# Own tokens first: normalising, turning and multiplying a core's own tokens ahead of the others in an attention and expert layer on 8 cores

## The chip, the cores and the metric

The kernel runs on 8 NeuronCores of one Trainium2 chip. The metric is the device time in microseconds of the slowest core. No core talks to another: cores 0 to 3 share batch 0, cores 4 to 7 batch 1, and each computes the output of 256 tokens (its **own tokens**), for which it needs keys and values of all 1024 tokens of its batch.

## The reference, cut to what matters

```
x:  [2, 1024, 128]
xn = layernorm(x)                                # no affine part
s  = attention(xn)                               # 16 heads of 8, causal, with biases, output projection
probs = softmax(xn @ Wr); top 2 of 8 experts, weights renormalised -> combine[token, expert]
f  = sum_e combine[:, e] * ((relu(xn @ Wg[e]) * (xn @ Wu[e])) @ Wd[e])        # DFF = 256
y  = x + s * silu(f)
```

The attention mask hides exactly the keys with j > i.

## The kernel before, in words

The 1024 tokens of a batch are 8 blocks of 128. A core owns 32 tokens of each block (every fourth), and the host puts them first inside their block: `OWN` = 32, `TOK` = 8 x 32 = 256. Everything is written with one instruction list per engine and explicit semaphores; there is no loop that the hardware runs. Four hand-written orders fix the order of the work: `PE_ORDER` (TensorE), `DVE_ORDER` (VectorE), `ACT_ORDER` (ScalarE), `POOL_ORDER` (GpSimd). An engine executes its list in order, so a wait holds back everything behind it. SyncE issues the transfers in its own fixed order.

The steps and their names:

- Load: `x_sb` in two halves of four blocks (L329, L331), `keys_sb` between them, then `values_sb`, the gate weights `w_g` (four transfers of two experts), the up weights `w_u` (four), half of the down weights `w_d`.
- Layernorm in the same two halves: `statistics`, `variance` (VectorE, L550, L555), `root` (ScalarE, logarithm and exponential, L439, L441), `refine` (three small steps, L563 to L567), `normalise` (L572). ScalarE first loads its table and fills ones into `rows` (L430).
- T0, T1: TensorE turns each half (four 128x128 transposes, L796); ScalarE copies it to `xn_t` (L447); VectorE picks the own tokens into `own_t` (L586).
- K0, K1 (keys, L801), Q (query, L819), L (router logits, L815), V0, V1 (values, L809).
- high, rest, mid, low: keys and query are cut into three bf16 parts (`terms`) by ScalarE (L457), VectorE (L683), ScalarE (L465), VectorE (L690). GpSimd copies some of them. SyncE spreads them to `rows` (L342), for heads pair by pair; the first transfers are waited for by the first score product.
- `step`: the router's top-2 on VectorE in 20 small steps. C turns its result (L843), S0 to S3 spread it over partitions (L852), and GpSimd multiplies it into the own tokens (`weighed`, L412).
- G0 to G7, U0 to U7 (L831), D0 to D7 (L862): gate, up and down products of the experts. ScalarE evicts G and U, GpSimd multiplies them (`hid`, L423).
- For each of four head groups g: A g.0 to A g.5 are scores of 64 queries by up to 512 keys, only for their maxima (L882, mask L890), reduced by VectorE (L697; L701 for the last group, one bank at a time). m g cuts the maxima in parts (L707 to L712), M g turns them (L898), SyncE places them in `rows` (L371). B g.0 to B g.4 compute the scores again with the maxima subtracted (L913, mask L924, L928), ScalarE takes the exponential (L515), P g.u multiply by values (L945), W and R normalise (L960, L740).
- The end: silu, the output projection (L972), x + s * g (L753, L754), and two transfers out (L376).

`keep_warm` (L760) issues products that nobody reads: `WARMING` = 72 at the start, `WARM_AT_END` = 9 at each of three places near the end. PSUM has eight banks; `banks_of` gives each step a bank, and `free` makes TensorE wait until the last user of that bank was read.

## Time and profile before

| | us |
|---|---|
| median of 3 runs | 81.77 (81.33 to 82.08) |
| the profiled execution | 81.85 |
| span of its slowest core (core 2) | 79.8 |
| spans of the eight cores | 77.4 to 79.8 |
| TensorE busy on core 2 | 69.4 (87%) |
| VectorE | 50.0 (63%) |
| ScalarE | 44.4 (56%) |
| GpSimd | 23.4 (29%) |

The span runs from the first to the last instruction of a core; the time of the execution has some us around it. A page of the profile is of the slowest core, but each core has a trace of its own, and their times can be laid side by side. PE is TensorE, DVE VectorE, ACT ScalarE, POOL GpSimd, SP SyncE; PEclk is the TensorE clock that was granted (1.00 is 2.4 GHz, 0.50 is 1.2 GHz). PEld is its weight load. In a table by stretch the columns are the stretch, its length, then busy us (x instructions) of PE, PEld, DVE, ACT and POOL, then PEclk, the busy share of the DMA engines and GB/s; of one tile or line alone only the engines that work on it stand there.

### The profile page before, as it was taken

The page shows a single profiled execution, that of the slowest core. Times are in us where ns is not written, and L with a number is a line of the kernel's source. Part 1 is how long each engine was busy: PE and PEld are TensorE (multiplying, and loading weights), DVE is VectorE, ACT ScalarE, POOL GpSimd, SP SyncE. Part 2 cuts the span into 40 slices and gives each one's busy share as a digit, 9 for nine tenths or more (in the row PEclk, how much of TensorE's full clock was granted, in tenths as well). Part 3 has the DMA queues.
Part 4 walks back from the last instruction along what each step waited for, and adds up shares of the span by engine and source line. Part 5 has one row for each costly group of instructions (what it writes and reads, how often), then busy time and mean ns, then how long its engine had stood idle before and what let it go on. Part 6 is the DMA issues. An engine that isn't in the chain of part 4 may idle for free.

```text
span 79.8 us, 2155 instructions; the slowest of 8 cores (77.4 to 79.8 us)
## 1 busy us (share of the span) xinstructions
PE 69.4 (87%) x879; PEld 46.6 (58%) x879; DVE 50.0 (63%) x137; ACT 44.4 (56%) x68; POOL 23.4 (29%) x35
## 2 busy tenths in 40 slices
PE   0997059999999999999996899998999999999950
PEld 0996044968964547557553654834555576656840
DVE  5155971479849858976799974657656900049560
ACT  6990222396957745420523305059879699997200
POOL 5970000325121467798397514200000000000000
PEclk9999995799999999999999999999999999999999
DMA  1799998600719898894000000000000000000002
GB/s 12 198 206 124 341 280 294 273 4 0 119 29 138 135 216 227 198 158 139 0 0 0 0 8 0 3 0 0 8 4 2 2 8 3 8 0 0 8 0 66
DMA packets 3649, 6.41 MB, mean 80 GB/s; under 512 B 456, under 2 KB 1528, under 8 KB 3640
## 3 DMA queue, kind: packets, MB, share of 16 engines
...
q8 instruction: 7, 0.11, 0.6%
q14 instruction: 2, 0.02, 0.1%
...
## 4 chain that ended last, share of the span: by engine, by line
PE 61%; DVE 21%; DMA 9%; issue 2%; ACT 2%; SPq 2%; DVEq 0%
PE ps L831 17%; PE ps L862 9%; PE ps L882 7%; PE ps L945 7%; DMA x_sb<-x 7%; DVE mx L701 6%; PE ps L913 4%; PE ps L801 3%; DVE mx L697 3%; DVE xn L572 3%; PE ps L809 2%; DMA rows<-m_turned 2%; PE ps L898 2%; PE ps L852 2%; PE ps L960 1%
## 5 line engine op out<-in xcount | busy, mean ns | idle before, releaser
L697 DVE TENSOR_REDUCE mx<-ps 128x2 f32<-128x1024 f32 (+1 forms) x18 | 18.4, 1045 | 6.0 <-PE ps L890 4.4
L515 ACT ACTIVATE probs<-ps 128x896 f32<-128x896 f32 (+1 forms) x20 | 17.8, 934 | 4.2 <-PE ps L924 3.9
L423 POOL TENSOR_TENSOR hid<-gate,up_sb 128x256 f32<-128x256 f32 x16 | 11.2, 725 | 7.5 <-ACT up_sb L476 7.5
L945 PE MATMUL ps<-probs,v_all 128*9 128x256 f32 (+7 forms) x256 | 11.1, 287 | 0.1
L882 PE MATMUL ps<-rows 64*64 64x512 bf16 (+2 forms) x96 | 8.9, 363 | 1.4 <-DVE mx L697 1.0
L476 ACT ACTIVATE up_sb<-ps 128x512 f32<-128x512 f32 x8 | 4.6, 592 | 9.5 <-PE ps L831 9.5
L760 PE MATMUL ps<-ident_h 128*128 128x128 bf16 x99 | 7.6, 244 | 1.9 <-POOL ident L385 1.9
L701 DVE TENSOR_REDUCE mx<-ps 128x1 f32<-128x512 f32 (+1 forms) x12 | 6.7, 597 | 3.8 <-PE ps L890 2.8
L831 PE MATMUL ps<-weighed,w_u 128*128 128x256 f32 x32 | 8.5, 398 | 0.0
L862 PE MATMUL ps<-hid,w_d 128*128 128x256 f32 x32 | 8.5, 398 | 0.0
L760 PEld LDWEIGHTS ps<-ident_h 128*128 128x128 bf16 x99 | 7.2, 111 | 2.0 <-POOL ident L385 1.9
L831 PE MATMUL ps<-own_t,w_g 128*128 128x256 f32 x32 | 8.2, 394 | 0.0
L913 PE MATMUL ps<-rows 64*128 64x256 bf16 (+15 forms) x128 | 7.4, 225 | 0.3 <-DMA rows<-m_turned 0.2
L882 PEld LDWEIGHTS ps<-rows 64*64 64x64 bf16 x96 | 2.7, 103 | 7.7 <-DVE mx L697 3.1
L831 PEld LDWEIGHTS ps<-own_t,w_g 128*128 128x128 f32 x32 | 6.0, 198 | 1.5 <-issue 0.5
L831 PEld LDWEIGHTS ps<-weighed,w_u 128*128 128x128 f32 x32 | 5.6, 189 | 1.9 <-issue 1.2
L945 PEld LDWEIGHTS ps<-probs,v_all 128*9 128x9 f32 x256 | 5.2, 90 | 2.4 <-issue 0.4
L862 PEld LDWEIGHTS ps<-hid,w_d 128*128 128x128 f32 x32 | 5.6, 189 | 1.5 <-issue 0.9
L913 PEld LDWEIGHTS ps<-rows 64*128 64x128 bf16 (+1 forms) x128 | 3.6, 94 | 4.8 <-issue 2.2
L469 ACT ACTIVATE gate<-ps 128x512 f32<-128x512 f32 x8 | 4.6, 593 | 3.0 <-PE ps L831 2.9
L412 POOL TENSOR_TENSOR weighed<-spread_sb,own_t 128x512 f32<-128x512 f32 x4 | 5.0, 1265 | 4.2 <-ACT spread_sb L490 4.2
L740 DVE RECIPROCAL inverse<-ps 128x8 f32<-128x8 f32 (+1 forms) x3 | 0.7, 225 | 7.3 <-PE ps L960 7.3
...
## 6 DMA issues: line engine op xcount, KB each, us to landing
...
```

Of the source, the lines that this page charges most:

```text
L412: nc.gpsimd.tensor_tensor(weighed[:, 2 * j:2 * j + 2, :], spread_sb[:, j, :].rearrange("p (e t) -> p e t", e=2), own.unsqueeze(1).to_broad ...
L423: nc.gpsimd.tensor_tensor(hid[:, e, half], gate[:, e, half], up_sb[:, (n - 1) % 3, half], ALU.mult)\
L469: nc.scalar.activation(gate[:, e, :], ps[:, BANKS[what][0], :], ACT.Relu).then_inc(relu_done, 1)
L515: nc.scalar.activation(probs[:, n % PROBS, :, 0:cols], ps[:, bank:bank + 2, 0:cols], ACT.Exp, scale=SCALE).then_inc(exp_done, 1)
L697: nc.vector.tensor_reduce(mx[:, g % 2, piece, :, pb], ps[:, bank:bank + 2, 0:keys], X, ALU.max, negate=True).then_inc(a_used, 1)
L701: nc.vector.tensor_reduce(mx[:, g % 2, piece, r, pb:pb + 1], ps[:, BANKS[what][r], 0:keys], X, ALU.max, negate=True).then_inc(a_used, 1)
L760: nc.tensor.matmul(ps[:, bank, 0:P], ident_h[:, :], ident_h[:, :], start=True, stop=True)
L831: last = nc.tensor.matmul(ps[:, bank, c * TOK:(c + 1) * TOK], weights[:, e, c * P:(c + 1) * P], moving, start=True, stop=True)
L862: last = nc.tensor.matmul(ps[:, bank, 0:TOK], w_d[:, e, c, :], hid[:, e, c * TOK:(c + 1) * TOK], start=(what == downs[0] and c == 0), stop ...
L882: last = nc.tensor.matmul(ps[64 * h:64 * (h + 1), BANKS[what][r], 0:keys], rows[side, 2 * g + h, 64 * pb:64 * (pb + 1)], rows[side, 2 * g ...
L913: nc.tensor.matmul(ps[:, bank + r, start:start + width(kb)], rows[side, 2 * g + h, TOK + kb * P:TOK + (kb + 1) * P], rows[side, 2 * g + h, ...
L945: last = nc.tensor.matmul(ps[head * SLOT:head * SLOT + VW, bank, first + kb * OWN:first + TOK], v_all[:, kb, g * G + head, :], probs[:, (n ...
```

## The change

The host orders a batch's tokens anew: first all 256 own tokens (two blocks of 128), then the other 768 (six blocks). They load in three parts, of 2, 3 and 3 blocks. The first part is normalised and turned by itself (T0, two transposes), and one copy by ScalarE makes `own_t`. Router, query and gate products wait for that alone. The other two parts are turned as T1 and T2; the last three blocks are normalised by ScalarE (scale and a `shift` that VectorE computes), the three before them by VectorE. ScalarE writes T1 and T2 with a stride into `xn_t`, GpSimd copies the own tokens there for the values' products, and each key product is two (own tokens from `own_t`, others from `xn_t`). `values_in` loads behind the second gate transfer. The four orders are new. The mask product of a B unit with two key blocks is one matmul instead of two. `WARMING` becomes 44 and `WARM_AT_END` 5. The second half of the output is stored from ScalarE's queue.

```
+PARTS = (slice(0, 2), slice(2, 5), slice(5, 8))
+REST = P - OWN
...
-WARMING, WARM_AT_END = 72, 9
+WARMING, WARM_AT_END = 44, 5
...
-B_UNITS = ((0,), (1,), (2, 7), (3, 6), (4, 5))
+B_UNITS = ((0,), (1,), (7, 2), (6, 3), (5, 4))
...
 PE_ORDER = """
-    T0 T1 K0 L G7 Q K1 G6 G5 G0 V1 V0 G1 G2 A0.0 C A0.1 S0 A0.2 G3 S2 S1 A0.3 G4 A0.4 U0 A0.5 S3 A1.0 U1 U2 A1.1
-    M0 D0 A1.2 D1 A1.3 U3 U6 A1.4 A1.5 U4 A2.0 D2 A2.1 U5 B0.0 A2.2 D3 D4 A2.3 M1 U7 A2.4 D5 A2.5 O D6 D7 A3.0
-    P0.0 B0.1 A3.1 B0.2 B0.3 P0.1 A3.2 B0.4 P0.2 B1.0 A3.3 B1.1 P0.3 B1.2 M2 A3.4 P0.4 B1.3 A3.5 B1.4 P1.0 P1.1
-    B2.0 B2.1 P1.2 M3 P1.3 B2.2 P1.4 P2.0 B2.3 P2.1 B2.4 P2.2 B3.0 P2.3 B3.1 P2.4 B3.2 P3.0 R1 B3.3 P3.1 B3.4
-    P3.2 P3.3 P3.4 R2 R3""".split()
+    T0 Q L G2 T1 T2 G5 K0 G4 K1 V0 C G1 V1 G7 G3 S0 A0.0 A0.1 G0 A0.2 S3 U1 A0.3 S1 A0.4 U0 A0.5 S2 A1.0 G6 A1.1
+    U3 U2 A1.2 D0 A1.3 U5 A1.4 M0 D1 A1.5 U4 A2.0 U7 A2.1 A2.2 U6 D2 D3 A2.3 D4 A2.4 D5 A2.5 B0.0 O D6 D7 A3.0
+    M1 P0.0 B0.1 A3.1 M2 B0.2 B0.3 P0.1 A3.2 B0.4 P0.2 B1.0 A3.3 B1.1 P0.3 B1.2 A3.4 P0.4 B1.3 A3.5 B1.4 B2.0
+    P1.0 P1.1 B2.1 M3 B2.2 P1.2 B2.3 P1.3 P1.4 B2.4 P2.0 P2.1 B3.0 P2.2 P2.3 B3.1 P2.4 B3.2 P3.0 B3.3 R1 B3.4
+    P3.1 P3.2 P3.3 P3.4 R2 R3""".split()
 DVE_ORDER = """
-    step step rest0 step step step step restq step step low0 lowq step step step step step step rest1 step step
-    step step step low1 A0.0 A0.1 A0.2 A0.3 A0.4 A0.5 m0 A1.0 A1.1 A1.2 A1.3 A1.4 A1.5 m1 A2.0 A2.1 A2.2 A2.3
-    A2.4 A2.5 o A3.0 m2 A3.1 A3.2 A3.3 A3.4 A3.5 m3 z1 R1 z2 z3 R2 R3""".split()
+    step step step step step step step step step step step step restq step step step step rest0 step step lowq
+    step low0 rest1 low1 A0.0 A0.1 A0.2 A0.3 A0.4 A0.5 m0 A1.0 A1.1 A1.2 A1.3 A1.4 A1.5 A2.0 A2.1 A2.2 m1 A2.3
+    A2.4 A2.5 o m2 A3.0 A3.1 A3.2 A3.3 z1 A3.4 A3.5 m3 z2 R1 z3 R2 R3""".split()
 ACT_ORDER = """
-    high0 G7 highq mid0 midq G6 e high1 G0 G5 V1 mid1 V0 G1 C G2 S0 G3 S2 S1 G4 U0 S3 U1 M0 U2 U6 U3 U4 B0.0 U5
-    U7 M1 Z B0.1 B0.2 B0.3 B0.4 B1.0 B1.1 M2 B1.2 B1.3 B1.4 B2.0 M3 B2.1 B2.2 B2.3 B2.4 B3.0 W1 B3.1 B3.2 B3.3
+    e highq G5 high0 midq G2 mid0 high1 C G4 mid1 V0 V1 G1 G7 S0 G3 G0 S3 U1 S1 S2 U0 G6 U2 U3 U5 U4 M0 U6 U7
+    B0.0 Z M1 B0.1 M2 B0.2 B0.3 B0.4 B1.0 B1.1 B1.2 B1.3 B1.4 B2.0 B2.1 M3 B2.2 B2.3 B2.4 B3.0 W1 B3.1 B3.2 B3.3
     B3.4 W2 W3""".split()
 POOL_ORDER = """
-    h0 d0 dq hq h1 d1 S0 S1 H0 H1 S3 S2 H2 H3 H4 H6 H5 H7""".split()
+    dq hq h0 d0 h1 d1 S0 S1 S3 H0 S2 H1 H3 H2 H4 H5 H6 H7""".split()
 
...
+        def natural(i):
+
+
+            return xn_t[:, chunk(i)].rearrange("p (k s) -> p k s", s=P)
...
-            sp.dma_start(x_sb[:, 0:HB, :], x[:, 0:HB, :]).then_inc(x_loaded[0], 16)
+            def tokens(i):
+                sp.dma_start(x_sb[:, PARTS[i], :], x[:, PARTS[i], :]).then_inc(x_loaded[i], 16)
+
+            tokens(0)
             sp.dma_start(keys_sb[:, :], keys_in).then_inc(keys_loaded, 16)
-            sp.dma_start(x_sb[:, HB:, :], x[:, HB:, :]).then_inc(x_loaded[1], 16)
-            sp.dma_start(values_sb[:, :], values_in).then_inc(values_loaded, 16)
+            tokens(1)
+            tokens(2)
...
             for i in range(4):
                 two(w_gate, gates_loaded, w_g, i)
+                if i == 1:
+                    sp.dma_start(values_sb[:, :], values_in).then_inc(values_loaded, 16)
...
-            for t in range(TILES):
-                sp.wait_ge(o_ready, t + 1)
-                sp.dma_start(out[:, t * P:(t + 1) * P], o_sb[:, t * P:(t + 1) * P]).then_inc(stored, 16)
+            sp.wait_ge(o_ready, 1)
+            sp.dma_start(out[:, 0:P], o_sb[:, 0:P]).then_inc(stored, 16)
...
+            pool.wait_ge(own_ready, 1)
+            nc.gpsimd.tensor_copy(xn_t[:, :].rearrange("p (k s) -> p k s", s=P)[:, :, 0:OWN],
+                                  own_t[:, :].rearrange("p (k u) -> p k u", u=OWN)).then_inc(own_placed, 1)
...
+            root(0, PARTS[0])
+            act.wait_ge(xn_turned, 1)
+            nc.scalar.activation(own_t[:, :], ps[:, 0, 0:TOK], ACT.Copy).then_inc(own_ready, 1)
+            root(1, slice(2, 8))
+            act.wait_ge(shift_ready, 1)
+            for k in range(5, 8):
+                last = nc.scalar.activation(xn[:, k, :], x_sb[:, k, :], ACT.Identity, scale=stat[:, 3, k:k + 1],
+                                            bias=shift[:, k:k + 1])
+            last.then_inc(xn_shifted, 1)
             for i in range(2):
-                act.wait_ge(xn_turned, i + 1)
-                nc.scalar.activation(xn_t[:, chunk(i)], ps[:, i, :], ACT.Copy).then_inc(xnt_ready, 1)
+                act.wait_ge(xn_turned, i + 2)
+                nc.scalar.activation(natural(i)[:, :, OWN:P],
+                                     ps[:, 1 - i, 0:HB * REST].rearrange("p (k v) -> p k v", v=REST),
+                                     ACT.Copy).then_inc(xnt_ready, 1)
...
+            act.wait_ge(o_ready, 2)
+            nc.scalar.dma_start(out[:, P:2 * P], o_sb[:, P:2 * P]).then_inc(stored, 16)
...
             statistics(0)
             variance(0)
             statistics(1)
-            refine(0)
+            refine(0, PARTS[0])
+            normalise(0)
             variance(1)
-            normalise(0)
-            refine(1)
+            statistics(2)
+            variance(2)
+            refine(1, slice(2, 8))
+            nc.vector.scalar_tensor_tensor(out=shift[:, 5:8], in0=mv[:, 5:8, 0], scalar=-1.0, in1=stat[:, 3, 5:8],
+                                           op0=ALU.mult, op1=ALU.mult).then_inc(shift_ready, 1)
             normalise(1)
-            for i in range(2):
-                dve.wait_ge(xnt_ready, i + 1)
-                nc.vector.tensor_copy(own_t[:, i * P:(i + 1) * P].rearrange("p (k u) -> p k u", u=OWN),
-                                      xn_t[:, chunk(i)].rearrange("p (k s) -> p k s", s=P)[:, :, 0:OWN])\
-                  .then_inc(own_ready, 1)
...
                 if kind == "T":
                     i = at[0]
-                    pe.wait_ge(xn_ready, i + 1)
-                    for k in range(HB):
-                        last = nc.tensor.transpose(ps[:, bank, k * P:(k + 1) * P], xn[:, i * HB + k, :], ident[:, :])
+                    if i == 2:
+                        pe.wait_ge(own_ready, 1)
+                        pe.wait_ge(xn_shifted, 1)
+                    else:
+                        pe.wait_ge(xn_ready, i + 1)
+                    for n, k in enumerate(range(8)[PARTS[i]]):
+                        last = nc.tensor.transpose(ps[:, bank, n * P:(n + 1) * P], xn[:, k, :], ident[:, :])
                     last.then_inc(xn_turned, 1)
                 elif kind == "K":
+                    c = at[0]
                     pe.wait_ge(keys_loaded, 16)
-                    pe.wait_ge(xnt_ready, at[0] + 1)
-                    nc.tensor.matmul(ps[:, bank, :], w_k, xn_t[:, chunk(at[0])], start=True, stop=True)\
+                    pe.wait_ge(own_ready, 1)
+                    pe.wait_ge(xnt_ready, c + 1)
+                    into = ps[:, bank, :].rearrange("p (k s) -> p k s", s=P)
+                    nc.tensor.matmul(into[:, :, 0:OWN], w_k, own_t[:, c * P:(c + 1) * P], start=True, stop=True)
+                    nc.tensor.matmul(into[:, :, OWN:P], w_k, natural(c)[:, :, OWN:P], start=True, stop=True)\
                       .then_inc(k_done, 1)
                 elif kind == "V":
                     i = at[0]
                     pe.wait_ge(values_loaded, 16)
-                    pe.wait_ge(xnt_ready, i + 1)
+                    pe.wait_ge(own_placed, 1)
+                    pe.wait_ge(xnt_ready, 2 if i == 1 or bank == 0 else 1)
                     for k in range(HB):
                         first = (i * HB + k) * P
                         last = nc.tensor.matmul(ps[:, bank, k * E:(k + 1) * E], xn_t[:, first:first + P], w_v,
                                                 start=True, stop=True)
                     last.then_inc(v_done, 1)
                 elif kind == "L":
-                    pe.wait_ge(own_ready, 2)
+                    pe.wait_ge(own_ready, 1)
                     for t in range(TILES):
                         last = nc.tensor.matmul(LOGITS[:, t * EXPERTS:(t + 1) * EXPERTS], own[:, t * P:(t + 1) * P],
                                                 w_router, start=True, stop=True)
                     last.then_inc(logits_done, 1)
                 elif kind == "Q":
+                    pe.wait_ge(keys_loaded, 16)
+                    pe.wait_ge(own_ready, 1)
                     nc.tensor.matmul(Q_AT, w_q, own, start=True, stop=True).then_inc(q_done, 1)
...
+                        pe.wait_ge(own_ready, 1)
...
                             diagonal, many = diagonal[:, :, 0:OWN], many.to_broadcast([64, 2, OWN])
-                            last = nc.tensor.matmul(diagonal, hidden[side, 0:P], many, start=False, stop=True)
                         else:
-                            for n in range(2):
-                                first = n * width(kbs[0])
-                                last = nc.tensor.matmul(diagonal[:, :, first:first + OWN], hidden[side, 0:P],
-                                                        many.to_broadcast([64, 2, OWN]), start=False, stop=(n == 1))
+                            w = width(kbs[0])
+                            diagonal = diagonal[:, :, 0:2 * w].rearrange("p h (n w) -> p h n w", n=2)[:, :, :, 0:OWN]
+                            many = many.unsqueeze(1).to_broadcast([64, 2, 2, OWN])
+                        last = nc.tensor.matmul(diagonal, hidden[side, 0:P], many, start=False, stop=True)
...
+        by_block = x[batch][tokens].reshape(BLOCKS, P, E)
+        order = np.concatenate([by_block[:, :OWN].reshape(-1, E), by_block[:, OWN:].reshape(-1, E)])
+        in_maps.append({"x": np.ascontiguousarray(order.reshape(BLOCKS, P, E).transpose(1, 0, 2)),
```

## Rows read from the trace of the kernel before

**Rows 1.** All cores' spans: core, us from first to last instruction, granted clock.

```profile
core 0: 78.4 us, clock 1.000
...
core 2: 79.8 us, clock 0.979
...
core 6: 77.4 us, clock 0.991
```

**Rows 2.** TensorE at A0.0, cores 2, 0, 6: start, us, operation [idle before <-releaser].

```profile
23.31 0.30 PE L882 MATMUL ps<-rows 64*64 64x256 bf16 x4
...
21.94 0.30 PE L882 MATMUL ps<-rows 64*64 64x256 bf16 x4 [1.05 <-DMA rows<-terms]
...
20.93 0.30 PE L882 MATMUL ps<-rows 64*64 64x256 bf16 x4
```

**Rows 3.** Core 2 by stretch: busy us of engines, granted clock, DMA, GB/s.

```profile
12.00:14.00 2.00, 2.00 (x6) 0.92 (x5) 0.23 (x1) 0.60 (x1) 0.00 (x0) 0.50 0.89 300
60.00:70.00 10.00, 9.71 (x260) 6.16 (x248) 3.00 (x10) 9.36 (x13) 0.00 (x0) 1.00 0.02 5
```

**Rows 4.** Core 2, timelines of ScalarE, VectorE and TensorE in the head.

```profile
2.04 3.61 ACT L430 ACTIVATE rows<-warm 16x4096 f32<-16x4096 f32 x1
...
14.28 0.69 ACT L457 ACTIVATE terms<-ps,keys_sb 128x512 bf16<-128x512 f32 x1 [1.18 <-PE ps L801]
...
6.95 0.87 DVE L550 BATCH_NORM_STATS2 bn<-x_sb 128x6 f32<-128x128 f32 x4 [1.77 <-DMA x_sb<-x]
...
8.44 0.38 DVE L555 BATCH_NORM_AGGREGATE mv<-bn 128x2 f32<-128x6 f32 x4
...
10.32 1.11 DVE L572 TENSOR_SCALAR xn<-x_sb,mv,stat 128x128 f32<-128x128 f32 x4
...
13.14 0.23 DVE L586 COPY own_t<-xn_t 128x128 f32<-128x128 f32 x1 [1.57 <-ACT xn_t L447]
...
9.88 0.66 PE L796 MATMUL ps<-ident,xn 128*128 128x128 f32 x4 [2.38 <-DVE xn L572]
```

**Rows 5.** Core 2, the four gate transfers: issue to landing in us.

```profile
DMA to landing us min/median/max: 6.8/7.1/7.5
```

**Rows 6.** Core 2, chain of work that ended last: start, us, engine, line, count.

```profile
16.42 0.86 PE ps L801 x2
...
19.87 1.78 PE ps L809 x16
...
24.45 0.37 PE ps L852 x2
...
25.16 1.06 PE ps L831 x4
...
74.06 0.50 PE ps L760 x9
```

**Rows 7.** SyncE's spread transfers on cores 2 and 0: durations, first and last start.

```profile
L342 SPq DMA_DIRECT2D rows<-terms x10: 571/598/2082, 18.9 to 31.7; - x10
...
L342 SPq DMA_DIRECT2D rows<-terms x10: 572/602/1945, 16.4 to 29.0; - x10
```

**Rows 8.** Core 2: VectorE in m0 and m1, GpSimd beside, TensorE at A2.2.

```profile
31.74 0.18 DVE L708 CAST m_parts<-top 128x8 bf16<-128x8 f32 x1
...
40.76 0.67 DVE L708 CAST m_parts<-top 128x8 bf16<-128x8 f32 x1
...
39.30 4.14 POOL L423 TENSOR_TENSOR hid<-gate,up_sb 128x256 f32<-128x256 f32 x6 [1.62 <-ACT up_sb L476]
...
44.12 0.41 PE L882 MATMUL ps<-rows 64*64 64x512 bf16 x4 [1.01 <-DVE mx L697]
```

**Rows 9.** Core 2, ScalarE's waits from 52 to 74 us: us, times, longest.

```profile
ACT probs L515 <- PE ps L924: 1.2, 2, 0.6
```

**Rows 10.** Warming products alone, 6 to 7 us, core 2 and then core 6.

```profile
6.00:7.00 1.00, 1.00 (x22) 1.00 (x20) 1.00 0.87 126
...
6.00:7.00 1.00, 1.00 (x12) 1.00 (x10) 1.00 0.70 106
```

More of the change, by code:

```diff
@@ L96, in banks_of @@
 def banks_of():
[L99 removed]
+    banks = {"T0": (0,), "T1": (1,), "T2": (0,), "K0": (2,), "K1": (3,), "V0": (1,), "V1": (0,), "L": (6,), "Q": (7,)}
     early, small = 0, 0
@@ L160, in build @@
         stat = sb("stat", [P, 4, BLOCKS])
+        shift = sb("shift", [P, BLOCKS])
         warm = sb("warm", [P, 4])
@@ L198, in build @@
         o_sb = sb("o_sb", [P, TOK])
-        x_loaded = [sem(f"x_loaded{i}") for i in range(2)]
+        x_loaded = [sem(f"x_loaded{i}") for i in range(3)]
         keys_loaded = sem("keys_loaded")
@@ L227, in build @@
         own_ready = sem("own_ready")
+        own_placed = sem("own_placed")
+        shift_ready = sem("shift_ready")
+        xn_shifted = sem("xn_shifted")
         k_done = sem("k_done")
@@ L432, in _, with root @@
                                  ACT.Copy).then_inc(low_ones_ready, 1)
-            def root(i):
-                at = slice(i * HB, (i + 1) * HB)
-                act.wait_ge(var_ready, i + 1)
-                nc.scalar.activation(logs[:, at], mv[:, at, 1], ACT.Ln, bias=warm[:, 3:4]).then_inc(act_step, 1)
+            def root(i, tiles):
+                act.wait_ge(var_ready, 2 * i + 1)
+                nc.scalar.activation(logs[:, tiles], mv[:, tiles, 1], ACT.Ln, bias=warm[:, 3:4]).then_inc(act_step, 1)
                 act.wait_ge(act_step, i + 1)
-                nc.scalar.activation(stat[:, 0, at], logs[:, at], ACT.Exp, scale=-0.5).then_inc(root_ready, 1)
-            root(0)
-            root(1)
+                nc.scalar.activation(stat[:, 0, tiles], logs[:, tiles], ACT.Exp, scale=-0.5).then_inc(root_ready, 1)
+            root(0, PARTS[0])
[7 more added lines that the diff above has]
+            last.then_inc(xn_shifted, 1)
             for i in range(2):
-                act.wait_ge(xn_turned, i + 1)
-                nc.scalar.activation(xn_t[:, chunk(i)], ps[:, i, :], ACT.Copy).then_inc(xnt_ready, 1)
+                act.wait_ge(xn_turned, i + 2)
+                nc.scalar.activation(natural(i)[:, :, OWN:P],
+                                     ps[:, 1 - i, 0:HB * REST].rearrange("p (k v) -> p k v", v=REST),
+                                     ACT.Copy).then_inc(xnt_ready, 1)
             act.wait_ge(keys_loaded, 16)
@@ L548, in statistics @@
                 dve.wait_ge(x_loaded[i], 16)
-                for k in range(i * HB, (i + 1) * HB):
+                for k in range(8)[PARTS[i]]:
                     last = nc.vector.bn_stats(bn[:, k, :], x_sb[:, k, :])
@@ L553, in variance, with refine @@
             def variance(i):
-                for k in range(i * HB, (i + 1) * HB):
+                for k in range(8)[PARTS[i]]:
                     last = nc.vector.bn_aggr(mv[:, k, :], bn[:, k, :])
                 last.then_inc(var_ready, 1)
-            def refine(i):
-                at = slice(i * HB, (i + 1) * HB)
+            def refine(i, at):
                 dve.wait_ge(root_ready, i + 1)
@@ L570, in normalise @@
             def normalise(i):
-                for k in range(i * HB, (i + 1) * HB):
+                for k in range(8)[PARTS[i]]:
                     last = nc.vector.tensor_scalar(xn[:, k, :], x_sb[:, k, :], mv[:, k, 0:1], stat[:, 3, k:k + 1],
```

2 lines of the change are left out of this document (removed).

## The prediction, made before the result

> **What bounds the kernel now.** I read the spans of all cores first. The time is that of the slowest of eight, and here it is core 2 with 79.8 us, core 0 with 78.4, core 6 with 77.4 [rows 1]. Then I looked for the place where they part, and the timeline of TensorE shows it: the first score product A0.0 starts at 23.31 us on core 2, 21.94 on core 0, 20.93 on core 6 [rows 2]. Span less that start is 56.49, 56.46, 56.47. So everything from A0.0 on takes 56.5 us on every core, and the kernel is two sums: the **head** up to A0.0, where cores differ, and the **tail** of 56.5 us. The execution took 81.85 us, 2.05 more than its span; it stands 0.08 above the median of the runs.
>
> The head is ended by three things. Core 6 is limited by TensorE's own queue of work. Core 0 had done that work and waited 1.05 us for the spread transfers of the terms. Core 2 lost time to the clock: TensorE had idled 2.38 us ahead of its first transposes, and between 12 and 14 us it ran at a granted clock of 0.50, the level of 1.2 GHz, though busy all the time [rows 3, 4].
>
> The tail is TensorE's from A0.0 to about 52 us (one idle stretch of 1.01 us lies in it, see (b)), and from 60 to 70 us TensorE is busy for 9.71 us of 10 and ScalarE for 9.36: both nearly full [rows 3].
>
> **The head, part by part.** Before, the own tokens are complete at 13.14 + 0.23 = 13.37 us [rows 4]. After, ScalarE still has to end its fill of ones at 2.04 + 3.61 = 5.65 us before the first root. Log and exponential are two small instructions, 0.5 us by estimate, so the root is there at 6.2. Refining took what lies between the end of the statistics, 6.95 + 0.87, and 8.44: 0.6 us. Two normalisations take 2 x 1.11/4 = 0.55 [rows 4]. T0 starts at about 7.4, ends 0.33 later (half of 0.66), and one copy by ScalarE follows: own tokens ready at 8.3, 5 us earlier.
>
> Only router, query and one gate product (G2) can use that. The rest still waits for the other tokens. All of x lies in the box by 6.95 us on core 2 now [rows 4]; the bytes up to there are the same in three parts, so the last part is there at 6.9 again. Then VectorE: statistics of three blocks 0.65 and 0.28 to gather them, root 0.55, refining 0.6, the new shift 0.2, three normalisations 0.83: 6.9 + 3.1 = 10.0, or 10.7 where the first group's steps still stand ahead of it. The last three blocks go through ScalarE beside this, hidden. Before, the last normalisation ended at 10.32 + 1.11 = 11.43 on core 2.
>
> Here stands the first new wait. G2 is ahead of T1 and T2 in TensorE's queue, and it needs the second gate transfer. That is issued in the same place as before, at about 3.1 us, and gate transfers land 6.8 to 7.5 us after issue on core 2 [rows 5]: 9.9 to 10.6, less some 0.5 us because the values' 146 KB now stand behind it (at the 300 GB/s of the first row of [rows 3]). I take 10.1, as other cores can be later, so G2 ends at 10.1 + 1.06 = 11.2 and T1 begins at 11.3. Queued behind it are T1, T2, G5 and K0, and all of keys and values waits with them.
>
> From 11.3 on TensorE is full: T1 and T2 1.0; K0 and K1 2 x 0.86; V0 and V1 1.78; S0 0.37, C 0.2 (the like of it, smaller; estimate); five gates (G5, G4, G1, G7, G3) 5 x 1.06 = 5.3 [rows 6]. That is 10.4 us, so TensorE reaches A0.0 at **21.7**.
>
> The other input of A0.0 is the spread. K0 ends at 11.3 + 1.0 + 1.06 + 0.86 = 14.2. Then high, rest, mid and low follow one another; the first took 0.69 us [rows 4] and I take all four alike, 2.8. So SyncE issues at 17.1. Before, it issued at 16.4 on core 0, and A0.0 began 5.5 us later; on core 2 it issued at 18.9 and was there within 4.4, without a wait [rows 2, 7]. So A0.0 starts between 21.5 and 22.6. The slowest core decides, and I take the late landing: **22.6**, against 23.31. The copy by GpSimd into the keys' array (128x256) is beside all this; only V waits for it, over 6 us later. Fewer warming products cost nothing by themselves; they end at about 6.6 at the latest and T0 comes at 7.4, a shorter gap, and the long gap of core 2 is filled with router, query and G2. I count the clock's dip as gone.
>
> **The tail, part by part,** from 56.5 us.
> (a) C and S0 now lie ahead of A0.0. TensorE is the bound behind it, so -0.2 - 0.37 = **-0.6** [rows 6].
> (b) The maxima step m1 sits between A1.5 and A2.0 on VectorE. Its five small operations ran beside GpSimd's products (4.14 us dense from 39.30) and took 0.67 us each; A2.2 then waited 1.01 us for a bank [rows 8]. Moved behind A2.2, with U6, D2, D3 (3.2 us) on TensorE ahead of A2.3, it is hidden even at that pace: -1.0. But m0 ran its copies at 0.18 us, in a pause of GpSimd [rows 8]. After, GpSimd gets S1, S3, H0, S2, H1 closer together, and by my schedule is busy from about 7.5 us after A0.0, just where m0 falls. At 0.67 it would end 2 us later, with A1.0's reduction behind it, and A1.2 has about 1.3 us to spare: a stall of 0.7. Net **-0.3**; bounds -1.0 and +0.3.
> The Trainium skill, SBUF — State Buffer, section "SBUF: two separate sides", speaks against the new order here: the port pair that VectorE and GpSimd share is "an exclusive lock, not a bandwidth split", and the loser waits for the other's whole instruction. By that rule m0 pays in full and the term is -0.3; without it the term would be -1.0. The slow m1 beside GpSimd agrees with it.
> (c) In the last third m2 no longer stands between the reductions of A3.0 and A3.1, and M2 is turned early, so B2.0 needn't wait for its maxima. ScalarE waited 1.2 us in two places for scored units there [rows 9]. But TensorE had only 0.29 us idle in the ten of [rows 3], and it has the same products to do. Bounds 0 and -1.0; I take **-0.5**. M1 becomes later and stands on ScalarE between Z and B0.1, in the longer of those two waits, 0.6 [rows 9]. Its maxima must be placed before B1.0: some 0.7 us of slack by my schedule, so nothing.
> (d) Nine warming products took 0.50 us [rows 6] ahead of R3 and again ahead of the projection, and in both places the operand was there before they ended. With five it is 0.28: -0.22 twice, **-0.4**. The one behind R3 lies beside VectorE.
> (e) One matmul instead of two for a pair's diagonal has the same columns: 0. Storing the second half from ScalarE's queue: SyncE stood free for it already, 0; no row shows a transfer issued there, and I bound it by -0.1 and +0.4. Reciprocal z2 moved ahead of R1: 0, R2 waited for TensorE.
> Tail: 56.5 - 0.6 - 0.3 - 0.5 - 0.4 = **54.7**. Span 22.6 + 54.7 = 77.3, execution 79.35, less 0.08: **79.3 us**.
>
> **The rivals.**
> 1. Everything lands well. No late spread transfer on any core (21.7) and m0 free of GpSimd (-0.7): the tail is then 54.7 - 0.7 = 54.0 and, with a little more of (c), 53.8: 21.7 + 53.8 + 2.0 = 77.5. For it: five of eight cores had no wait for the spread. Against: three cores had it, and one is enough.
> 2. The shorter warm-up leaves the clock low. Between 6 and 7 us core 2 ran 22 warming products and core 6 only 12, the pace of 2.4 and of 1.2 GHz, though the granted clock reads 1.00 on both [rows 10]. At the lower pace 44 products take 4.7 us and end at about 6.6; core 6 was not up by then. A core that has not risen runs T0, Q, L, G2, T1, T2, G5 and K0 at 1.2 GHz: K0 ends 2.3 us later, the spread is issued at 19.4 and A0.0 starts at 24.2 on a core with ordinary landing: 24.2 + 54.7 + 2.0 = 80.9. For it: 28 products are gone that brought core 6 up. Against: TensorE is more busy between 7 and 11 us than before.
> The Trainium skill, TensorE: Matmul & The Clock Gate, section "What's actually happening", says that "the default state is throttled, and activity releases the throttle". By that rule taking products away is what makes this rival possible; the times in it are from the rows.
> 3. The tail gives its gains back: m0 stalls by all of 1.0, and B1.0 or B2.0 waits for its maxima, so only (a) and (d) stay: 22.6 + 55.7 + 2.0 = 80.3.
> 4. Slower than before. The mechanism of rival 2, lasting: the clock stays at 1.2 GHz through keys, gates and values. Each us at that level costs 0.5; from T1 at 11.3 up to A0.0 it is 10.4 us of work at half speed. If half of it runs so, A0.0 is at 21.7 + 5.2 = 26.9: 26.9 + 54.7 + 2.0 = 83.6. It decides from the point where A0.0 passes 25.1 us (25.1 + 54.7 + 2.05 = 81.85). Against: core 2 was back at the upper level from 16 us on, behind dense work, so each such stretch was short.
> That the change doesn't do what it says is in part my forecast: own tokens come 5 us earlier, but A0.0 only 0.7.
>
> **How the numbers follow.** Forecast 0.45 (its own range 78.4 to 80.2), rival 1 0.22, rival 2 0.15, rival 3 0.12, rival 4 0.06. A measurement of this kernel can't tell less than about 1% (0.8 us) from no change. Rival 1, the forecast and rival 3 are faster by more than that, and half of rival 2: faster 0.84, same 0.11, slower 0.05. The range takes in rival 1 and reaches to rival 2's value: 77.4 to 81.0; outside are half of rival 2 and rival 4.
>
> **What would show it.** Own tokens ready at 8 to 8.5 us. G2 on TensorE held until a gate transfer lands at about 10, T1 right behind it. A0.0 on the slowest core at 22 to 23 and waiting for the spread there. No granted clock under 1 in the first 20 us. Span less start of A0.0 the same on all cores, 54.7. m1 slow and harmless, m0 at 0.67 us an operation and a short wait of A1.2 behind it; no wait at A2.2. I am wrong if the clock falls on several cores, if G2 starts after 11.5, or if span less A0.0 is still above 55.7 or under 53.7.

## The result and the profile after

The changed kernel takes **88.35 us**, the median of four executions (87.49 to 88.76), against 81.64 for four of the kernel before beside it (81.33 to 82.08). The ratio is 1.079, 95% interval 1.067 to 1.091. It is slower by 8%; 79.3 was predicted, with a range up to 81.0. The profiled execution is the one of 87.49 us: span 85.3 us on the slowest core and 2.2 outside it. In some executions of any of these kernels one core, or several cores of a die, run some us longer at a lower clock; each execution of the changed kernel shows such a core, and the ratios of the other kernels are made of undisturbed executions.

All cores' spans, and with them the granted clock, are read first, as before:

```profile
core 0: 85.3 us, clock 0.900
core 1: 79.2 us, clock 0.977
core 2: 80.7 us, clock 0.951
...
core 5: 81.4 us, clock 0.953
```

Before, core 2 alone of the eight had a mean clock under 0.98 [rows 1]. After, seven of eight do (core 7 has 0.992), and core 0 is 4 us behind the next, core 5.

The same place as in [rows 2], A0.0, on cores 0, 1 and 2 (start, us, operation, idle time before it and its releaser):

```profile
26.45 0.30 PE L921 MATMUL ps<-rows 64*64 64x256 bf16 x4 [1.49 <-DMA rows<-terms]
...
24.02 0.30 PE L921 MATMUL ps<-rows 64*64 64x256 bf16 x4 [1.04 <-DMA rows<-terms]
...
25.53 0.30 PE L921 MATMUL ps<-rows 64*64 64x256 bf16 x4 [1.54 <-DMA rows<-terms]
```

A0.0 starts between 24.02 and 26.45 us on all cores, where it started at 20.93 to 23.31 on the three of [rows 2], and every core now waits for the spread. Span less that start is 55.1 to 55.3 on seven cores and 58.9 on core 0. So there are two losses: the head is longer on every core, and core 0 loses 3.7 us more behind it.

Core 0 in stretches of 2 us, the view of [rows 3] (stretch, length, busy us of TensorE, weight load, VectorE, ScalarE and GpSimd, then granted clock, DMA share, GB/s):

```profile
6.00:8.00 2.00, 0.79 (x8) 0.52 (x5) 0.78 (x4) 0.07 (x1) 0.00 (x0) 1.00 1.06 378
8.00:10.00 2.00, 0.44 (x2) 0.20 (x2) 1.86 (x12) 0.38 (x1) 0.00 (x0) 1.00 0.92 248
10.00:12.00 2.00, 1.85 (x7) 1.70 (x8) 1.29 (x9) 0.88 (x4) 0.40 (x1) 0.56 1.06 130
12.00:14.00 2.00, 2.00 (x6) 1.53 (x7) 1.73 (x11) 0.89 (x3) 0.00 (x0) 0.50 0.86 265
14.00:16.00 2.00, 2.00 (x9) 1.82 (x8) 0.62 (x4) 1.34 (x4) 0.00 (x0) 0.50 0.95 378
16.00:18.00 2.00, 2.00 (x8) 1.53 (x8) 1.17 (x6) 0.79 (x3) 0.00 (x0) 0.73 0.10 41
...
26.00:28.00 2.00, 1.55 (x18) 1.10 (x19) 1.09 (x2) 0.09 (x1) 0.95 (x1) 0.82 1.00 130
28.00:30.00 2.00, 2.00 (x9) 0.60 (x7) 1.05 (x2) 0.60 (x1) 0.00 (x0) 0.50 0.92 170
...
34.00:36.00 2.00, 2.00 (x8) 1.15 (x12) 0.62 (x2) 0.00 (x0) 2.00 (x2) 0.50 0.93 186
36.00:38.00 2.00, 2.00 (x20) 0.66 (x13) 1.27 (x2) 0.79 (x2) 0.48 (x1) 0.61 0.68 166
```

The clock column falls twice. The **first fall** stands from 10.2 to 17.1 us, while TensorE is fully busy; from 6 to 10 us, ahead of it, TensorE was busy for 1.23. The **second fall** begins 0.8 us after the wait ahead of A0.0 has ended and lasts from 27.3 to 37.5 us, again with TensorE full all the time.

Where the head starts late shows in the timelines of VectorE, TensorE and ScalarE on core 0 (compare [rows 4]), with the first gate product and the spread's issue:

```profile
1.92 4.87 PE L787 MATMUL ps<-ident_h 128*128 128x128 bf16 x44 [1.92 <-POOL ident L401]
...
7.19 0.68 DVE L579 BATCH_NORM_STATS2 bn<-x_sb 128x6 f32<-128x128 f32 x3 [2.55 <-DMA x_sb<-x]
...
8.49 0.60 DVE L600 TENSOR_SCALAR xn<-x_sb,mv,stat 128x128 f32<-128x128 f32 x2
...
9.15 0.44 PE L827 MATMUL ps<-ident,xn 128*128 128x128 f32 x2 [2.36 <-DVE xn L600]
...
9.62 0.38 ACT L463 ACTIVATE own_t<-ps 128x256 f32<-128x256 f32 x1 [3.56 <-PE ps L827]
...
11.78 2.05 PE L870 MATMUL ps<-own_t,w_g 128*128 128x256 f32 x4
...
13.62 1.49 PE L827 MATMUL ps<-ident,xn 128*128 128x128 f32 x6
...
21.17 5.08 SPq L357 DMA_DIRECT2D rows<-terms  x6
```

The own tokens' x lay there at 3.87 us, but their refining and normalising stand on VectorE behind the statistics of the second part (L579, three blocks), which waited 2.55 us for its transfer. So T0 starts at 9.15 instead of 7.4. TensorE, out of warming products at 6.79, idles 2.36 us ahead of it. Then the four products of G2 take 2.05 us, where four took 1.06 [rows 6]. The spread is issued at 21.17, against 17.1 in the forecast.

On core 1 the own tokens came in time, and the fall came all the same:

```profile
7.42 0.44 PE L827 MATMUL ps<-ident,xn 128*128 128x128 f32 x2 [0.63 <-DVE xn L600]
8.43 0.67 PE L857 MATMUL ps<-own_t,keys_sb 128*128 128x256 f32 x2 [0.56 <-ACT own_t L463]
...
10.72 2.07 PE L870 MATMUL ps<-own_t,w_g 128*128 128x256 f32 x4 [1.28 <-DMA w_g<-w_gate]
12.59 1.49 PE L827 MATMUL ps<-ident,xn 128*128 128x128 f32 x6
```

Here the new wait is the one foreseen: G2 held until its gate transfer lands, 1.28 us. TensorE idles three times between the warming products and G2: 0.63, 0.56 and 1.28 us. Query runs at full pace (0.67 us), then G2 takes 2.07 us. T1 begins 1.3 us later than forecast, 0.6 of it because the gate transfer landed later and the rest because G2 ran at half pace. G2 takes 2.05 to 2.08 us on all eight cores.

The tail on core 1, answering to [rows 8], VectorE in m0, the product that GpSimd runs beside its last step, and TensorE at A1.2:

```profile
31.57 0.18 DVE L735 CAST m_parts<-top 128x8 bf16<-128x8 f32 x1
31.79 0.56 DVE L736 TENSOR_TENSOR m_rest<-top,m_parts 128x8 f32<-128x8 f32 x1
32.38 0.66 DVE L738 CAST m_parts<-m_rest 128x8 bf16<-128x8 f32 x1
33.08 1.20 DVE L739 TENSOR_TENSOR m_parts<-m_rest,m_parts 128x8 bf16<-128x8 f32 x1
...
32.97 1.26 POOL L431 TENSOR_TENSOR weighed<-spread_sb,own_t 128x512 f32<-128x512 f32 x1
...
34.92 0.41 PE L921 MATMUL ps<-rows 64*64 64x512 bf16 x4 [0.76 <-DVE mx L724]
```

m0 now runs beside GpSimd and A1.2 waits 0.76 us, as forecast (0.7). By the exclusive lock of the Trainium skill (SBUF — State Buffer, section "SBUF: two separate sides") m0 pays in full, and the rows agree: its last step, 1.20 us instead of 0.18, ends at 34.28, just behind GpSimd's product (34.23).

Against the kernel before, the profiled execution is 5.6 us longer: head +3.14 (26.45 less 23.31); tail -1.3 (55.2 less 56.5) and then +3.7 by the second fall; outside the span +0.14.

### The profile page after: what moved, and what is told of

It reads as the page before. It is cut to its first block, busy times and chain, and to the rows that moved or that the text cites. A ratio compares the mean times of both kernels' runs of the same rounds, so it can differ in the third digit from the quotient of the medians.

```text
span 85.3 us, 2041 instructions; the slowest of 8 cores (79.2 to 85.3 us)
## 1 busy us (share of the span) xinstructions
PE 74.2 (87%) x819; PEld 47.2 (55%) x819; DVE 49.6 (58%) x133; ACT 45.6 (53%) x72; POOL 23.7 (28%) x36
## 4 chain that ended last, share of the span: by engine, by line
PE 61%; DVE 19%; DMA 11%; issue 2%; SPq 2%; ACT 1%; DVEq 0%
PE ps L870 18%; PE ps L921 9%; PE ps L983 9%; DMA x_sb<-x 6%; DMA rows<-terms 5%; PE ps L952 5%; PE ps L901 5%; DVE mx L728 5%; DVE mx L724 4%; PE ps L929 2%; PE ps L827 2%; PE ps L891 2%; PE ps L937 1%; PE ps L998 1%; PE ps L857 1%
## 5 line engine op out<-in xcount | busy, mean ns | idle before, releaser
L921 PE MATMUL ps<-rows 64*64 64x512 bf16 (+2 forms) x96 | 9.8, 401 | 2.2 <-DMA rows<-terms 1.5
L870 PE MATMUL ps<-own_t,w_g 128*128 128x256 f32 x32 | 11.1, 487 | 0.0
L870 PE MATMUL ps<-weighed,w_u 128*128 128x256 f32 x32 | 10.7, 470 | 0.0
L983 PE MATMUL ps<-probs,v_all 128*9 128x256 f32 (+7 forms) x256 | 10.4, 287 | 0.0
L921 PEld LDWEIGHTS ps<-rows 64*64 64x64 bf16 x96 | 2.9, 108 | 10.2 <-issue 6.8
L870 PEld LDWEIGHTS ps<-own_t,w_g 128*128 128x128 f32 x32 | 7.1, 238 | 1.9 <-issue 0.6
L870 PEld LDWEIGHTS ps<-weighed,w_u 128*128 128x128 f32 x32 | 6.5, 223 | 2.8 <-issue 2.1
L787 PE MATMUL ps<-ident_h 128*128 128x128 bf16 x59 | 6.2, 290 | 1.9 <-POOL ident L401 1.9
L787 PEld LDWEIGHTS ps<-ident_h 128*128 128x128 bf16 x59 | 5.7, 136 | 1.9 <-POOL ident L401 1.9
L983 PEld LDWEIGHTS ps<-probs,v_all 128*9 128x9 f32 x256 | 4.5, 90 | 2.5 <-issue 0.2
L929 PE MATMUL ps<-values_sb 64*64 64x256 bf16 x64 | 5.0, 295 | 0.0
```

Source lines behind the costliest of these rows:

```text
L787: nc.tensor.matmul(ps[:, bank, 0:P], ident_h[:, :], ident_h[:, :], start=True, stop=True)
L870: last = nc.tensor.matmul(ps[:, bank, c * TOK:(c + 1) * TOK], weights[:, e, c * P:(c + 1) * P], moving, start=True, stop=True)
L921: last = nc.tensor.matmul(ps[64 * h:64 * (h + 1), BANKS[what][r], 0:keys], rows[side, 2 * g + h, 64 * pb:64 * (pb + 1)], rows[side, 2 * g ...
L929: last = nc.tensor.matmul(ps[64 * h:64 * (h + 1), BANKS[what][r], keys - 2 * P:keys], ident64[side, :], hidden[side, :], start=False, stop ...
L983: last = nc.tensor.matmul(ps[head * SLOT:head * SLOT + VW, bank, first + kb * OWN:first + TOK], v_all[:, kb, g * G + head, :], probs[:, (n ...
```

## The experiments

The theory to be tested had three parts: the 44 warming products are too few (T); the second statistics, in front of the own tokens' normalisation, opens the gap ahead of T0 (S); the 1.5 us wait ahead of A0.0 brings the second fall (F). The rivals were that the new order itself causes the fall, or that it comes from the transfers. In the F kernels 24 unread warming products stand in that wait.

**after_w72**

```diff
-WARMING, WARM_AT_END = 44, 5
+WARMING, WARM_AT_END = 72, 5
```

> The changed kernel with 72 warming products instead of 44, nothing else. Theory (clock: TensorE leaves the warm-up at the pace of 1.2 GHz or falls back to it, runs query to keys at that pace, and one core falls again for 10 us behind the wait for the spread): query, router and G2 take half as long as in the changed kernel, A0.0 on the slowest core comes at 24.5 instead of 26.5, the second fall is not touched by it and stays possible: 81.8 us without it, 85.5 with it. Rival (the new order itself and the later spread transfers are the loss, the clock only goes with it): 87 to 88.5.

Measured: 81.43 and 81.68 us, and 85.94 and 85.70 with one core each at 83.8 and 83.5 us. The undisturbed ratio to before is 1.010 (1.002 to 1.018). In the profile A0.0 starts at 21.84 to 24.09, and only core 2 shows a first fall:

```profile
12.00:14.00 2.00, 2.00 (x8) 1.58 (x8) 1.69 (x11) 1.38 (x4) 0.00 (x0) 0.50 1.04 366
```

In the undisturbed executions one number gives back most of the loss. The second fall is rarer, but not gone, and where it comes the time is 85.7 to 85.9.

**before_w44**, the kernel before with that edit alone:

```diff
-WARMING, WARM_AT_END = 72, 9
+WARMING, WARM_AT_END = 44, 9
```

> The kernel before with 44 warming products instead of 72, nothing else. Clock theory: the gap between warm-up and first transposes grows from 0 to 2.4 us to some 2 to 3.3 us on every core, all cores run transposes to first gates at half pace, A0.0 on the slowest core 24.5 to 25: 83.5 us, and more if a core also falls behind the wait for the spread. Rival (order): within 0.5 of 81.7.

Measured: 83.52 us in the one undisturbed execution, so there is no ratio, and three at 87.45 to 88.51 where several cores were slow at once, from which nothing is concluded. In the trace of the first, K0 takes 1.91 or 1.92 us on all eight cores; in the kernel before it took 1.02 on seven and 1.92 on core 2 alone. Core 7, before and then with 44 products:

```profile
11.57 1.02 PE L801 MATMUL ps<-xn_t,keys_sb 128*128 128x512 f32 x2
...
12.49 1.92 PE L801 MATMUL ps<-xn_t,keys_sb 128*128 128x512 f32 x2
```

So the first fall needs nothing of the new order and not its transfers. The short warm-up is enough.

**after_stats** (S alone, 44 products):

```diff
-            statistics(1)
             refine(0, PARTS[0])
             normalise(0)
+            statistics(1)
```

> The changed kernel with VectorE's statistics of the second part of x behind the normalising of the own tokens instead of ahead of it. Theory (the own tokens are held back by a wait for tokens that aren't theirs): T0 starts at 7.4 us on every core instead of 7.4 to 9.6, the gap behind the warm-up is under 0.7 us everywhere, own tokens ready at 8.3; the other tokens' normalising ends no earlier. If that gap is what lets the clock fall: 84 us. If the cores had simply not risen when the shorter warm-up ended: TensorE stays at half pace, A0.0 moves by under 0.5 us, 87 us.

Measured: 82.62 and 83.10 undisturbed, ratio 1.026 (1.017 to 1.035). The profiled execution took 82.88, another 84.10, and two took 87.65 and 88.42, with three cores each at 83.2 to 86.2 us, on both dies: the long fall on more than one core. T0 starts at 7.35 on all cores, as expected. But the gap ahead of it is 0.56 to 1.51 us and not under 0.7 everywhere, as the 44 products end earlier on some cores. The clock still falls on six cores, and A0.0 is at 22.57 to 25.46. Cores 0 and 2 kept it: they idled 0.56 us ahead of T0 and 0.56 ahead of query, and found their gate transfer landed. Core 3 idled 0.61 and 0.57 and then 0.87 more ahead of G2. G2 on core 2 and on core 3:

```profile
9.23 1.11 PE L870 MATMUL ps<-own_t,w_g 128*128 128x256 f32 x4
...
10.24 2.07 PE L870 MATMUL ps<-own_t,w_g 128*128 128x256 f32 x4 [0.87 <-DMA w_g<-w_gate]
```

The late statistics were a cost of their own, but moving them does not hold the clock on six of eight cores. The gap ahead of T0 is only the first of the idle times.

**after_fill** (F alone, 44 products):

```diff
                         pe.wait_ge(dve_step, 1)
+                        pe.wait_ge(*terms_done(low_done, DVE_ORDER, "lowq"))
+                        keep_warm(24)
```

> The changed kernel with 24 products that nobody reads ahead of A0.0, where TensorE waits 1.0 to 1.5 us for the spread. If the long second fall of the clock (one core, 27 to 37 us) comes from this idle stretch: no core shows it, the slowest core's span is A0.0 at 26.5 + 55.2 = 81.7, 83.8 us. Rival (the fall has another cause, such as the score products themselves): 87.5 to 88.5 and the fall is still there on one core.

Measured: 83.19 to 83.74 in all four executions, ratio 1.033 (1.028 to 1.039). A0.0 stays late (23.58 to 25.88), span less A0.0 is 55.1 to 55.3 on every core. The changed kernel without the filler had one core at 85.3 to 86.6 us in each of its four executions; here none is over 81.6. The second fall is gone, the first is not.

**w72_fill** (72 products and F) and **w72_fill_stats** (72, F and S):

> The changed kernel with both mends of the clock: 72 warming products and 24 unread products in the wait ahead of A0.0. Theory (the loss is the clock, in two places, each with its own idle stretch): no core falls in either place in any execution, A0.0 at 23.0 to 24.1 on the slowest core, tail 55.2, every run between 80.5 and 82.0. Rival (the filler cured the second fall only because the first was there too, or by chance): some runs near 85.5 as with 72 products alone.

> As w72_fill, and VectorE's statistics of the second part behind the normalising of the own tokens. T0 then follows the warm-up at once (it ends at 7.5 to 8.9 us). The other tokens' chain is not shorter. If that chain and the gate transfer ahead of T1 set the head, the time stays within 0.5 us of w72_fill; if the own tokens' late start did, 1 us less.

Measured: w72_fill 80.9 us median over twelve, ratio 0.998 (0.994 to 1.002). Two of its twelve, 82.19 and 82.27, lie above the expected 82.0; in these and in one of 81.72 a core has a mean clock of 0.977 to 0.979, as core 2 of the kernel before, so "no core falls" was a miss. w72_fill_stats took 80.31 over ten, 0.993 (0.989 to 0.998), one of them at 87.12 with two cores slow together. In its profile the cores are alike, 77.8 to 78.2 us at a mean clock of 0.994 to 1.000, and the first fall is gone. It is not gone for good: of 18 executions of two later kernels with the same head (w72_fs_m0, w72_fs_m01) three have a core at 0.978 or 0.979.

Core 2 of this kernel on TensorE shows the head as the prediction meant it, with the filler as its last part:

```profile
10.27 1.13 PE L870 MATMUL ps<-own_t,w_g 128*128 128x256 f32 x4 [0.51 <-DMA w_g<-w_gate]
11.34 1.14 PE L827 MATMUL ps<-ident,xn 128*128 128x128 f32 x6
...
21.25 1.51 PE L787 MATMUL ps<-ident_h 128*128 128x128 bf16 x24
22.69 0.30 PE L923 MATMUL ps<-rows 64*64 64x256 bf16 x4
```

T1 stands at 11.34 (forecast 11.3) and the work ahead of the filler ends at 21.2 to 21.5 on all cores (forecast 21.7). A0.0 starts at 22.7 here (forecast 22.6), but now because of the filler.

**w72_stats** (72 and S, no filler):

> The changed kernel with 72 warming products and the second statistics behind the own tokens' normalisation, but without the filler ahead of A0.0. It is the run w72_fill_stats less its filler. If the long fall of a single core's clock behind A0.0 comes from TensorE's wait ahead of it, it is back in some executions (time 83 to 86 in those), and the others show 79.5 to 80.3, as the 1.44 us of filler are gone and A0.0 then waits for the spread at 21.6 to 22.5. If the fall came only from the short warm-up and the late own tokens, all executions lie at 79.5 to 80.3.

Measured: 79.95 to 80.12 in four executions, 80.96 in one, and 85.48 in one with core 3 alone at 83.3 us. Ratio 0.989 (0.983 to 0.995). The long fall is back, in one of six. In the profile A0.0 waits 0.36 to 1.31 us for the spread. Core 3 there waited the longest and kept its clock, so the wait doesn't force the fall.

**w72_fill_k0**, w72_fill_stats with K0 right behind the transposes:

```diff
-    T0 Q L G2 T1 T2 G5 K0 G4 K1
+    T0 Q L T1 T2 K0 G2 G5 K1 G4
```

> As w72_fill_stats, with K0 directly behind T1 and T2 and the gate products G2 and G5 behind it, and the eviction of K0's parts moved forward with it. Theory (the spread transfer is issued late because K0 stands behind two gate products and a gate transfer): first spread issue at 15.5 to 16.5 instead of 17.5 to 19, A0.0 not waiting for it but for TensorE's own work, on the slowest core at 22.0 to 22.5, 79.5 to 80 us. Rival (the landing of x sets it): within 0.5 of w72_fill_stats.

Measured: 82.7 us in three executions (and 88.69 in one with two cores of a die at 86.3 and 86.5), ratio 1.021 (1.015 to 1.028): a miss. T1 waits for its normalisation and stays at 11.37 (core 1), so taking G2 from ahead of it leaves TensorE idle for 0.9 us and adds the 1.06 us of G2 behind; on five cores the clock fell again. G2 ahead of T1 costs nothing, since it fills a gap.

**before_m1**, the kernel before with one move of the change's tail:

```diff
-    A1.5 m1 A2.0 A2.1 A2.2 A2.3
+    A1.5 A2.0 A2.1 A2.2 m1 A2.3
@@ TensorE
-    A2.3 M1 U7 A2.4 D5 A2.5 O
+    A2.3 U7 A2.4 D5 A2.5 M1 O
```

> The kernel before with the maxima step m1 behind A2.2 on VectorE and its turn M1 behind A2.5 on TensorE, nothing else. Span less start of A0.0 was 56.5 us; without the 1.01 us wait of A2.2 it is 55.5 and the time 80.1 to 80.5. If VectorE is then late elsewhere, 56.3 or more and no change.

Measured: 79.97 us, ratio 0.987 (0.981 to 0.993); span less A0.0 is 55.34 to 55.45, so -1.1 of the tail.

**before_m1_w5_m2** adds the other two terms:

```diff
-WARMING, WARM_AT_END = 72, 9
+WARMING, WARM_AT_END = 72, 5
@@ VectorE, TensorE, ScalarE
-    o A3.0 m2 A3.1              B0.1 A3.1 B0.2 ... B1.2 M2 A3.4      B1.1 M2 B1.2
+    o m2 A3.0 A3.1              B0.1 A3.1 M2 B0.2 ... B1.2 A3.4      B0.1 M2 B0.2 ... B1.1 B1.2
```

> The kernel before with three edits of the tail: m1 behind A2.2 as in the run before_m1, five warming products instead of nine in the last stage, and m2 ahead of A3.0 with M2 right behind A3.1. Terms (c) and (d) of the prediction said -0.5 and -0.4 for the last two. If they hold, span less start of A0.0 falls from the 55.4 us of before_m1 to 54.5, and the time to 79.1 (79.97 less 0.9). Rival: TensorE had almost no idle time in the last third, so (c) is nothing and only part of (d) comes: 55.2 us behind A0.0 and 79.8 in all.

Measured: 78.45, 78.55 and 79.57 undisturbed (median of all six 79.76), ratio 0.975 (0.965 to 0.985). Span less A0.0 is 54.73 to 54.89: another -0.6 for (c) and (d), where the prediction had -0.9. This version beats both kernels. It keeps the old head (A0.0, core 0):

```profile
21.65 0.30 PE L882 MATMUL ps<-rows 64*64 64x256 bf16 x4 [0.44 <-DMA rows<-terms]
```

**w72_fs_m0** and **w72_fs_m01**, w72_fill_stats with m0, and then m1 too, out of GpSimd's way:

```diff
-    m0 A1.0 A1.1 A1.2 A1.3 A1.4 A1.5 A2.0 A2.1 A2.2 m1 A2.3 A2.4 A2.5 o
+    A1.0 A1.1 A1.2 A1.3 A1.4 A1.5 m0 A2.0 A2.1 A2.2 m1 A2.3 A2.4 A2.5 o     (w72_fs_m0)
+    A1.0 A1.1 A1.2 A1.3 A1.4 A1.5 m0 A2.0 A2.1 A2.2 A2.3 A2.4 A2.5 m1 o     (w72_fs_m01)
```

> w72_fill_stats with m0 behind A1.5, where VectorE waits for TensorE and GpSimd stands idle, and M0 behind A2.2. If m0 beside GpSimd is what cost the tail 0.76 us at A1.2 (the prediction's term (b) and the rule of the exclusive lock), m0's operations take 0.18 us, A1.2 no longer waits and span less start of A0.0 falls from 55.2 to 54.4 us: time 79.5. If the bank is late for another reason, A1.2 still waits and the tail stays at 55.2: time 80.3.

> w72_fs_m0 with m1 moved too, behind A2.5. There it no longer stands between two reductions for which A2.3 waited 0.38 us. If both maxima steps were the whole of what the tail lacked, span less start of A0.0 is 54.1 and the time 79.2. If m1 and m2 now stand one behind the other ahead of A3.0's reduction and B2.0 or A3.1 waits for them, the 0.4 us come back and the tail is 54.5 or more.

Measured: 80.23 and 80.29 us, span less A0.0 55.01 to 55.16 in both: -0.2 and then nothing. A1.2 no longer waits, but the next bank that VectorE has to free does. First TensorE at its only such wait in that stretch, then VectorE in m0, core 2 of w72_fs_m0:

```profile
41.34 0.41 PE L923 MATMUL ps<-rows 64*64 64x512 bf16 x4 [0.94 <-DVE mx L724]
...
39.09 0.17 DVE L736 TENSOR_TENSOR m_rest<-top,m_parts 128x8 f32<-128x8 f32 x1
39.29 0.73 DVE L738 CAST m_parts<-m_rest 128x8 bf16<-128x8 f32 x1
40.05 0.65 DVE L739 TENSOR_TENSOR m_parts<-m_rest,m_parts 128x8 bf16<-128x8 f32 x1
```

GpSimd's next products reached m0 at its new place. The time is the rival's (80.3), its reason is not: the waits of A1.2 (0.76) and A2.3 (0.38) are both gone, and one of 0.94 stands in their place. That is the 0.2 us. In w72_fs_m01 m1 and m2 run at 0.18 us an operation, but TensorE has the same waits as in w72_fs_m0, so there was nothing left to gain.

## Why the prediction was wrong

**The head, first step: own tokens ready at 8.3 us.** Wrong on five of eight cores: 10.0 on core 0. I let the own tokens' refining follow the root and passed over statistics(1), which the diff shows in front of it on VectorE and which waits for its own transfer. T0 came at 7.4 to 9.6 us. With that line moved (after_stats) it is 7.35.

**The head, the step that failed most: "I count the clock's dip as gone".** I argued that the gap ahead of T0 gets shorter and that router, query and G2 fill the rest. The gap was 2.36 us on core 0 and 3.24 on core 2, no shorter than the 2.38 of before [rows 4]; but core 1, with 0.63, ran G2 at half pace too, since it idled again ahead of query (0.56) and of G2 (1.28). The last is the very wait that the prediction calls the first new one; by its own times the own tokens are ready at 8.3 and G2 starts at 10.1, and query and router take only 1.0 us (8.43 to 9.44 on core 1), but it counted that stretch as filled. Its argument in rival 2, that TensorE is more busy between 7 and 11 us than before, was wrong too: it is busy for 1.29 us on core 0 and 1.73 on core 1, where it was 2.97 and 1.69, and 1.15 on core 2, the one core that fell.

The number of warming products was the lever: 72 instead of 44 brings the profiled A0.0 from 24.0 to 26.5 down to 21.8 to 24.1. I had this in rival 2 at 0.15 and in rival 4 at 0.06. The mechanism of rival 2 came, but its price agrees by luck: it gave A0.0 24.2 with everything from T0 to K0 at half pace, and core 1 shows 24.02 with only G2, T1 and T2 so, and with a later gate transfer and a slower chain to the spread. The chance was too low. [rows 10] had already shown two cores with different states at 6 to 7 us under the same reading of 1.00, with 72 products; that should have weighed more. Rival 2's rule of the Trainium skill, TensorE: Matmul & The Clock Gate, "What's actually happening", that activity releases the throttle, agrees with these runs: with 44 products K0 (before_w44) or G2 (the changed kernel) ran at half pace on all eight cores; with 72, K0 in the kernel before and G2 in after_w72 were slow on core 2 alone (1.92 and 1.47 us).

**Rival 4, slower than before,** named the right mechanism, in part. It has A0.0 at 26.9 by a clock that stays low through half of the work up to A0.0, and 83.6 us. Core 0 has A0.0 at 26.45. But it got there by the late tokens (1.7 us) together with nearly 7 us at the lower level, and not by a low clock through to the values, so that this number is near is luck. The measured 88.35 lies above every rival.

**No step foresaw the second fall.** A0.0's wait for the spread was forecast, and priced as its length alone. On one core in each of four executions it was followed by some 10 us at 0.50 (core 0 in the profile: from 27.3 to 37.5), worth 3.7 us. That is what takes the kernel from 83.6 us (core 5: 81.4 of span and 2.2 outside) to 87.5. Only that profile shows the place of the fall; in the other executions it is inferred from a core's span, 3 to 6 us above the median core. The wait's part in it rests on such counts. Without filler: four of four executions of the changed kernel, two of six of after_stats (three cores each), two of four of after_w72, one of six of w72_stats. With it: no single core in 48 executions of six kernels, though in two of the 48 two cores of one die were slow together. Not settled: why core 0, and not core 2 with a wait as long. The kernel before has a single core over 3.2 us above the median core in 7 of 47 executions, at a mean clock of 0.958 where the cores counted above have 0.87 to 0.91; no trace shows whether that is the same fall. before_m1 and before_m1_w5_m2 had none in ten, though A0.0 waited up to 1.04 us there without filler. So the filler removes the long fall of a single core, and why the wait brings it on one core and not on another stays open.

**The spread: issue 17.1 and 5.5 us to A0.0.** From K0's end to the issue the forecast had 2.9 us; it takes 3.3, on core 1 (15.88 to 19.19) as on core 2 of w72_fill_stats (14.21 to 17.52). Core 1 started A0.0 4.8 us behind its issue. So issue was late by what K0 was late, and 0.4 more.

**G2 and TensorE's work.** G2 held by a gate transfer at about 10, T1 at 11.3, TensorE free at 21.7: all three appear once the clock is kept (10.27, 11.34, 21.3). But the spread then lands between 0.36 and 1.31 us later than the work ends, and A0.0 in w72_stats is at 21.7 to 23.6, against 20.9 to 21.7 in before_m1_w5_m2 with the old head (which has C and S0, 0.57 us by the forecast, behind A0.0). The old order starts K0 at 10.8 to 11.7 us on the seven cores of the kernel before that kept their clock and issues the spread at 16.4 to 17.3; the new one reaches K0 at 13.2 and the spread at 17.5 at best. Even with the clock kept, the new order brings the spread no sooner: own tokens come early, but T1, T2, G2 and G5 stand ahead of K0.

**The tail: 54.7 forecast, 55.1 to 55.3 measured** on the seven cores at full clock behind A0.0. The number is near because two errors cancel. The stretch behind A0.0, up to 0.1 us before the end of the span, on before (core 0), before_m1 (core 1), before_m1_w5_m2 (core 4) and the changed kernel (core 1), in the view of [rows 3]:

```profile
21.94:78.30 56.36, 51.34 (x749) 31.47 (x749) 36.09 (x66) 30.43 (x46) 16.11 (x20) 1.00 0.21 46
21.67:77.00 55.33, 51.25 (x749) 31.46 (x749) 34.85 (x66) 30.58 (x46) 16.12 (x20) 1.00 0.23 48
20.89:75.60 54.71, 50.66 (x738) 30.73 (x737) 35.02 (x66) 30.29 (x46) 16.12 (x20) 0.99 0.23 49
24.02:79.10 55.08, 49.78 (x709) 28.85 (x709) 36.99 (x66) 29.03 (x44) 15.78 (x20) 1.00 0.20 45
```

TensorE's work fell by 1.56 us where (a) and (d) said 1.0. Its idle time was to fall by 0.8, by (b) and (c), and rose by 0.3, from 5.02 to 5.30 us. Of (b), m1's move gives 1.1 in before_m1 (forecast 1.0) and A1.2 waits 0.76 (0.7), but A2.3 waits 0.38 us for m1 at its new place, which I had called hidden, and taking m0 away gives back only 0.2 (w72_fs_m0). Of (c), nothing shows: (c) and (d) together give 0.6 in before_m1_w5_m2, all of it work, while the idle time stays at 4.1. In the changed kernel M3 also waits 0.37 us for m3, against 0.16 in before_m1_w5_m2. The bound "under 55.7" held.
